# A vision-transformer layer with a quantised gated MLP: up tiles evicted two banks at a time, and the first down tile prepared in two chunks

## What was changed

Each up tile leaves PSUM in one activation over its two neighbouring banks, which waits for both chunks and then raises the semaphore by two; before, each chunk had its own activation. The gate tiles stay as they were. In the down stage the first product tile is scaled and cast chunk by chunk: product of chunk 0, cast of chunk 0, product of chunk 1, cast of chunk 1. TensorE's products with the high part of the first tile wait for the cast of their own chunk; the low part of that tile is still made whole, after both casts. The semaphore `oq_ready` is raised by the second half product only.

```diff
-            evacuate(up, 1, up_done, up_ready, 0)
+            def evacuate_pair(m):
+                act.wait_ge(up_done, CH * (m + 1))
+                act.activation(up[:, m, :].rearrange("p (c t) -> p c t", c=CH), bank(TILEB[CH * m % 6], CH), ACT.Copy,
+                               scale=wrow[:, 1, m:m + 1]).then_inc(up_ready, CH)
+
+            evacuate_pair(0)
...
             gate_sigmoid(0)
-            evacuate(up, 1, up_done, up_ready, 1)
+            evacuate_pair(1)
             gate_sigmoid(1)
...
                 if m == 0:
-                    dve.wait_ge(ohi_ready, 1)
+                    dve.wait_ge(ohi_ready, CH)
...
-            scaled_product(0)
-            dve.wait_ge(oq_ready, 1)
-            dve.tensor_copy(prod_hi[:, 0, :], prod_q[:, 0, :]).then_inc(ohi_ready, 1)
+            dve.wait_ge(tq_ready, 1)
+            dve.wait_ge(uq_pool_ready, 1)
+            for c in range(CH):
+                cs = slice(c * CT, (c + 1) * CT)
+                dve.scalar_tensor_tensor(prod_q[:, 0, cs], silu_q[:, 0, cs], fac[:, 4:5], up_q[:, 0, cs], ALU.mult,
+                                         ALU.mult).then_inc((oq_half_ready, oq_ready)[c], 1)
+                dve.wait_ge((oq_half_ready, oq_ready)[c], 1)
+                dve.tensor_copy(prod_hi[:, 0, cs], prod_q[:, 0, cs]).then_inc(ohi_ready, 1)
             product_low(0)
...
                 if k == 0:
-                    pe.wait_ge(ohi_ready, 1)
+                    pe.wait_ge(ohi_ready, c + 1)
```

More of the change, by code:

```diff
@@ L224, in build @@
             sem(n) for n in ("uabs_ready", "tabs_ready", "ohi_act_ready", "factors_ready"))
-        silu_pool_ready = sem("silu_pool_ready")
+        silu_pool_ready, oq_half_ready = sem("silu_pool_ready"), sem("oq_half_ready")
         mxup_ready, mxsilu_ready = sem("mxup_ready"), sem("mxsilu_ready")
@@ L609, in _, with evacuate @@
             out_mean(1)
-            def evacuate(dst, i, done, ready, m):
+            def evacuate(m):
                 for c in range(CH):
-                    act.wait_ge(done, CH * m + c + 1)
-                    act.activation(dst[:, m, c * CT:(c + 1) * CT], bank(TILEB[(CH * m + c) % 6]), ACT.Copy,
-                                   scale=wrow[:, i, m:m + 1]).then_inc(ready, 1)
+                    act.wait_ge(gate_done, CH * m + c + 1)
+                    act.activation(gate[:, m, c * CT:(c + 1) * CT], bank(TILEB[(CH * m + c) % 6]), ACT.Copy,
+                                   scale=wrow[:, 0, m:m + 1]).then_inc(gate_ready, 1)
             def to_int(dst, src, i, m, ready):
@@ L621, in _ @@
             for m in range(FK):
-                evacuate(gate, 0, gate_done, gate_ready, m)
+                evacuate(m)
             def gate_sigmoid(m):
@@ L634, in _ @@
             gate_sigmoid(0)
-            evacuate(up, 1, up_done, up_ready, 1)
+            evacuate_pair(1)
             gate_sigmoid(1)
-            evacuate(up, 1, up_done, up_ready, 2)
+            evacuate_pair(2)
             gate_sigmoid(2)
-            evacuate(up, 1, up_done, up_ready, 3)
+            evacuate_pair(3)
             gate_sigmoid(3)
-            evacuate(up, 1, up_done, up_ready, 4)
-            evacuate(up, 1, up_done, up_ready, 5)
+            evacuate_pair(4)
+            evacuate_pair(5)
             gate_sigmoid(4)
```

## The program it belongs to

```python
def act_qdq(x):
    scale = max(max(abs(x)) / 32767, 1e-12)
    return clip(round(x / scale), -32768, 32767) * scale

x = act_qdq(layernorm(h))
up = act_qdq(x @ lpbq_dequant(w_up).T)      # 4-bit weights in blocks of 32
gate = act_qdq(x @ lpbq_dequant(w_gate).T)
sig = fixed_qdq_u16(sigmoid(gate))
gate = act_qdq(gate * sig)
o = act_qdq(gate * up)
h = h + o @ lpbq_dequant(w_down).T
```

## Baseline

| what | before |
|---|---|
| median of three runs | 145.1 us |
| the profiled execution | 144.58 us |
| its span in the trace | 142.5 us |
| TensorE matmuls busy | 127.5 us (89%) |
| VectorE busy | 121.0 us (85%) |
| ScalarE busy | 89.2 us (63%) |
| GpSimd busy | 23.4 us (16%) |
| share of the chain that ended last | TensorE 52%, VectorE 33%, ScalarE 6%, issue 6% |

### Its profile

How to read it: one execution, slowest core, us unless ns; L and a number is a source line. 1 busy time by engine, 2 the same in 40 slices (tenths; PEclk the granted TensorE clock), 3 DMA queues, 4 the chain that set the end, 5 groups by cost and what they waited for, 6 DMA issues and landing times.

```text
span 142.5 us, 1989 instructions
## 1 busy us (share of the span) xinstructions
PE 127.5 (89%) x675; PEld 100.1 (70%) x675; DVE 121.0 (85%) x226; ACT 89.2 (63%) x173; POOL 23.4 (16%) x48
## 2 busy tenths in 40 slices
PE   6999989999698999999999999899999833968992
PEld 6777767787576777777777776687777623856770
DVE  0766988999999999689999987997767999899943
ACT  0636435977248859780479208966759999798610
POOL 3000000000100000000000000010028969983000
PEclk9999999999999999999999999999999995599999
DMA  4999996000000000000000000000000000000004
GB/s 140 322 368 416 427 419 253 0 0 2 0 0 2 0 0 5 0 0 0 0 0 0 5 0 0 0 0 2 5 0 0 0 0 2 0 5 0 0 0 166
DMA packets 4041, 9.04 MB, mean 63 GB/s; under 512 B 576, under 2 KB 2624, under 8 KB 3776
## 3 DMA queue, kind: packets, MB, share of 16 engines
q1 hardware_dynamic: 3024, 8.03, 14.7%
q10 hardware_dynamic: 1008, 0.90, 2.0%
HBM read 8.34 MB, written 0.59 MB: 63 GB/s over the span
## 4 chain that ended last, share of the span: by engine, by line
PE 52%; DVE 33%; ACT 6%; issue 6%; POOL 0%; DVEq 0%; ACTq 0%; POOLq 0%
PE ps L1124 17%; PE ps L1309 11%; PE ps L1150 4%; DVE arena L1043 3%; PE ps L1442 3%; DVE mx L1050 3%; PE ps L1232 3%; DVE bmax L668 2%; PE ps L1391 2%; PE ps L1386 2%; PE ps L1387 2%; DVE ffn_lo L714 1%; PE ps L1243 1%; DVE arena L788 1%; PE ps L1265 1%
## 5 line engine op out<-in xcount | busy, mean ns | idle before, releaser
L1232 PE MATMUL ps<-mean_w 128*128 128x128 f32 x96 | 16.1, 329 | 4.9 <-DVE mx L1050 3.3
L1232 PEld LDWEIGHTS ps<-mean_w 128*128 128x128 f32 x96 | 15.0, 239 | 5.9 <-DVE mx L1050 3.5
L1124 PE MATMUL ps<-xk,wkey 128*128 128x288 f32 x64 | 16.1, 407 | 0.0
L1309 PE MATMUL ps<-front,wval 128*128 128x288 f32 x64 | 16.0, 406 | 0.0
L1124 PEld LDWEIGHTS ps<-xk,wkey 128*128 128x128 f32 x64 | 12.1, 190 | 3.6 <-issue 0.4
L1309 PEld LDWEIGHTS ps<-front,wval 128*128 128x128 f32 x64 | 12.2, 190 | 3.4
L614 ACT ACTIVATE arena<-ps,wrow 128x288 f32<-128x288 f32 x24 | 11.4, 506 | 4.0 <-PE ps L1391 4.0
L1386 PE MATMUL ps<-x_hi,ffn_hi 128*128 128x288 f16 x48 | 12.7, 286 | 0.0
L1387 PE MATMUL ps<-x_hi,ffn_lo 128*128 128x288 f16 x48 | 12.7, 286 | 0.0
L512 ACT ACTIVATE front<-ps 128x288 f32<-128x288 f32 x16 | 6.6, 410 | 8.8 <-PE ps L1124 8.6
L1391 PE MATMUL ps<-x_lo,ffn_hi 128*128 128x288 f16 x48 | 9.8, 286 | 0.0
(11 more groups left out here) (182 smaller groups left out, 319.5 us busy)
## 6 DMA issues: line engine op xcount, KB each, us to landing
wkey<-wkey_dram SPq DMA_DIRECT2D x1, 1024.0 KB, 10.1
wval<-wval_dram SPq DMA_DIRECT2D x1, 1024.0 KB, 12.1
front<-patches_dram ACTq DMA_DIRECT2D x6, 144.0 KB, 4.5
front<-patches_dram SPq DMA_DIRECT2D x1, 864.0 KB, 6.1
front<-wtok_dram SPq DMA_DIRECT2D x6, 128.0 KB, 4.0
ffn_raw<-wgate_dram SPq DMA_DIRECT2D x1, 768.0 KB, 7.9
ffn_raw<-wup_dram SPq DMA_DIRECT2D x1, 768.0 KB, 13.3
ffn_raw<-wdown_dram SPq DMA_DIRECT2D x1, 768.0 KB, 14.7
```

Source lines behind the costliest of these rows:

```text
L1124: last = pe.matmul(dst, w[:, k, m * P:(m + 1) * P], src[:, c, k, :], start=(k == 0), stop=(k == blocks - 1))
L1232: pe.matmul(ps[:, b, 0:P], mean_w[:, :], mean_w[:, :], start=True, stop=True)
L1309: last = pe.matmul(bank(VALB[c] + m), wval[:, k, m * P:(m + 1) * P], hidden[:, k, c * CT:(c + 1) * CT], start=(k == 0), stop=(k == HK - 1))
```

## A guess before measuring

The prediction asked which engine ends each wait: GpSimd's conversion at the up tiles, VectorE's road to the second down tile. Sum: 145.1 - 0.05 + 0.3 = about 145.35 us; predicted 145.3 us, range 144.7 to 145.8.

## Measured

The edit hardly moved the run time (+0.44%).

The changed kernel took 145.76 us, the median of 15 runs, against 145.05 us for the kernel before, run beside it 15 times. The ratio is 1.0044 with a 95% interval of 1.0024 to 1.0063: about 0.64 us slower (0.0044 x 145.05). One execution of each kernel took about 267 us; it counts in the medians and not in the ratio. The profiled execution took 145.16 us with a span of 143.1 us, where before had 142.5 us.

The account below looks back on a forecast made before the run.

Parts of the forecast that it names:

- a gain of 0.05 us: Up tiles: the likely gain from evicting each tile with one activation, out of 0 to 0.13 us.
- The chunks: First down tile: one more product and one more cast on VectorE add 2 x 0.16 = 0.32 us before the second product.
- the earlier start of TensorE: Down stage: TensorE can start the first chunk about 0.4 us earlier, but already waited 0.29 us for the second tile's cast.
- The second up tile: VectorE's second maximum starts about 0.13 us earlier; the lead is lost at the second sigmoid product, which needs GpSimd's integer conversion.
- nothing in the change moves GpSimd's start: Up tiles: GpSimd was busy in one piece before its integer conversion, and the change leaves that piece's start where it was.
- only the second tile is waited for: Up tiles: a pair saves 0.13 us of ScalarE per tile, but VectorE waits only for the second; 0 to 0.13 us gained.
- runs its fixed order without idling: Up tiles: from the second sigmoid product on, VectorE works through its fixed order with no idle time.

Follow-up runs that it names:

- pairs alone: Up tiles evicted by two-bank activations, down stage as in the kernel before; against that kernel 145.12 us beside 145.41 us, ratio 0.9992 (0.9970 to 1.0014).

## Afterwards

### Why the prediction was right in direction and too small in size

The kernel got slower by about 0.64 us (145.05 to 145.76 us, ratio 1.0044, interval 1.0024 to 1.0063). The prediction was 145.3 us, a change below half a per cent, range 144.7 to 145.8 us; the measured time lies at the upper end of it. That it lies inside is owed to the width of the range: the sum had a gain of 0.05 us where there was a loss of 0.27 us. The main cause is VectorE's longer road to the second down tile: from the first down product to TensorE's second tile it took 3.15 us before and 3.50 us after, and every kernel of the study agrees (3.47 to 3.50 us in the three with the chunks in this order, 3.15 to 3.16 us in the four without chunks). The second cause is the activation over two banks at the last up tile: from the first sigmoid to the end of VectorE's fifth sigmoid product it took 12.71 us before, 12.98 us after. Together 0.35 + 0.27 = 0.62 us.

**The chunks: right.** The prediction took 0.16 us, the length of a VectorE instruction of six elements, as the fixed cost of each added instruction, and got 0.32 us for two. Measured were 0.35 us. The halves of the product took 0.52 and 0.54 us where the whole took 0.82 us, the halves of the cast 0.23 and 0.24 us where the whole took 0.31 us. That is 0.40 us more in recorded lengths, and some of it overlapped: the second half product started 0.15 us after the first cast. The Trainium skill, "VectorE: DVE Perf Modes", section "The TRN2 errata", gives a measured fixed term of about 150 cycles for a copy, and 0.96 GHz for VectorE, so an estimate of 0.16 us per instruction from that page; the halved cast agrees (0.16 us more), the halved product costs more (0.24 us).

That the earlier start of TensorE brings nothing was right too: it waited 0.78 us for the second tile instead of 0.29 us. With the chunks kept and only the low part of the first tile moved behind the second tile's product, the stretch fell from 3.50 to 3.13 us, so what stands ahead of the second product on VectorE is what counts.

**The second up tile: right.** Its earlier eviction (forecast 0.13 us; VectorE's maximum started 0.15 us earlier against the first sigmoid) was to be lost at GpSimd's integer conversion, and was: VectorE then stood idle for it, 0.40 us. A detail wasn't seen: the prediction held that nothing in the change moves GpSimd's start. VectorE's first sigmoid product now started 0.11 us before GpSimd's one-element multiplication instead of just after it, and that took 0.69 instead of 0.19 us; the next GpSimd operation, which was held up before (0.57 us), took 0.19 us. This made the second sigmoid product 0.11 us later against the first sigmoid, but it wasn't on the path: with the second tile evicted by chunk, this delay was gone and the stretch stayed at 12.97 us.

**The step that failed: only the second tile is waited for, 0 to 0.13 us gained.** The prediction priced the pair by ScalarE's time alone (0.64 us where two took 0.77 us; measured 0.62 us from start to next start) and overlooked that a pair also waits for both of its chunks. By the last tile ScalarE had caught up with TensorE: it stood idle 0.73 us for the second chunk and evicted both after it, and its order behind that came 0.23 us later. The prediction then held that behind the second sigmoid product VectorE "runs its fixed order without idling". It does not idle there, but its fifth sigmoid product ends by GpSimd's product of the last tile, which waits for ScalarE: in every trace VectorE's instruction ended 0.60 to 0.63 us after GpSimd's, whenever it had itself begun (1.05 to 1.48 us long). So the 0.2 us passed from ScalarE to GpSimd to VectorE, with no semaphore between the last two. With only the last tile evicted by chunk again, the stretch went back to 12.67 us (pairs alone) and 12.66 us (whole change); that shows the cause. The other five pairs, kept in both, left a gain of 0.04 to 0.05 us against 12.71 us.

The time of the pairs alone doesn't show it: 145.12 us beside 145.41 us, ratio 0.9992 (0.9970 to 1.0014). Nine of the 23 executions of before in that comparison ran with a lower granted clock (0.963 to 0.964) and averaged 145.64 us against 145.02 us for the rest, and none with the pairs did. Whether the pairs have to do with that is open; in another comparison the kernel before had that clock in 2 of 17 executions, and the other kernels that were timed repeatedly had it in 1 of 14 to 3 of 12.

### What to carry to other kernels

Merging two evictions into one saves a fixed cost but waits for the later producer: merge where the evicting engine is behind (five such pairs gained 0.04 to 0.05 us here), and keep the last tile in pieces where it has caught up. Cutting a tile in two on the engine that sets the pace costs two fixed costs (0.35 us here), which come back only if the consumer was waiting for that very tile and not for the next one. A slower operation without a wait ahead of it is worth a look at its neighbour: the end of VectorE's two-input products was set by when GpSimd let go, and a shift of 0.2 us on a third engine came through that way.

### What the runs showed of the hardware that was not expected

- VectorE's product of two SBUF tensors and GpSimd's operations held each other up for a whole instruction. Of VectorE's sigmoid products the fourth, with GpSimd idle beside it, took 0.76 us; the fifth took 1.05 to 1.48 us beside GpSimd's product, ending 0.60 to 0.63 us behind it in all eight traces; GpSimd's one-element multiplication took 0.19 to 0.20 us where it began before VectorE's first product and 0.69 us where it began after it. The Trainium skill, "SBUF — State Buffer", section "Who interferes with whom", says that a VectorE instruction with two SBUF inputs contends with a GpSimd instruction that reads SBUF, and the page's section "Summary: rules for kernel authors" that the second one to issue then fully blocks until the first finishes; these rows agree.
- An activation over two banks with a scale per row took 0.72 to 0.74 us for 576 elements, where one bank of 288 took 0.50 us. No run has 576 elements with such a scale in one bank, so whether the second bank has a cost of its own is not shown.
- TensorE's clock came back at different times in executions of nearly the same work. In two of the traces TensorE stood idle for 3.3 to 3.4 us and the granted clock fell to half (1.2 GHz); from 124 us it was full again (2.4 GHz) in the one, and in the other it was half until 128 us. In the three traces where it was half until then, the stretch from the fifth sigmoid product to the first down product was 0.25 us longer (9.96 to 9.97 instead of 9.71 to 9.72 us), because the transpose of the last scale stood behind filler matmuls at half clock.
